# Cross attention: weighted sums in two visits of six tiles, statistics moved among and behind the maxima, two key projections issued one item ahead

**Trace summary.** One profiled execution on the slowest core, in us unless ns is written; L12 is line 12 of the kernel. 1 busy time (PEld: TensorE's weight loads), 2 busy tenths in 40 slices (PEclk: granted clock), 3 DMA queues, 4 the chain that ended last, 5 costly groups with the idle time before them and its releaser, 6 DMA issues. The chain is left out here.

```text
span 1984.1 us, 57062 instructions
## 1 busy us (share of the span) xinstructions
PE 1765.1 (89%) x20836; PEld 1389.2 (70%) x20836; DVE 1361.9 (69%) x3027; ACT 1155.5 (58%) x1501; POOL 639.7 (32%) x577
## 2 busy tenths in 40 slices
PE   5677569999999999999999569999999999999995
PEld 4444347777777777777777448777778777788874
DVE  3478477777777777777775346667666666767755
ACT  2255436666656666666666546666666666666653
POOL 1388454444444444444440111111111111111103
PEclk9899779999999999999999879999999999999997
DMA  2000045555555555555543055666555555556540
GB/s 54 1 0 0 29 114 124 121 119 121 127 124 123 123 125 126 127 127 124 123 107 64 13 134 128 136 132 130 129 128 128 127 127 128 130 130 133 124 91 19
DMA packets 92241, 206.97 MB, mean 104 GB/s; under 512 B 53532, under 2 KB 59452, under 8 KB 92156
## 3 DMA queue, kind: packets, MB, share of 16 engines
q1 hardware_dynamic: 90188, 204.85, 46.0%
q10 hardware_dynamic: 1968, 0.96, 0.2%
HBM read 51.83 MB, written 0.92 MB: 27 GB/s over the span
## 5 line engine op out<-in xcount | busy, mean ns | idle before, releaser
L938 DVE TENSOR_REDUCE c_part_max<-ps 128x1 f32<-128x500 f32 x1344 | 839.1, 671 | 330.9 <-PE ps L1051 330.8
L971 ACT ACTIVATE c_probs<-ps 125x896 f32<-125x896 f32 x768 | 697.0, 917 | 336.2 <-PE ps L1075 245.6
L1051 PE MATMUL ps<-c_k_hi,c_q_blk 128*128 128x500 f32 x1344 | 533.0, 444 | 27.5 <-DVE c_k_lo L929 22.5
L1075 PEld LDWEIGHTS ps<-c_q_op,c_k_op 103*125 103x125 f32 x3072 | 454.6, 190 | 116.5 <-issue 65.1
L1075 PE MATMUL ps<-c_q_op,c_k_op 103*125 103x224 f32 x3072 | 498.6, 285 | 12.7 <-DMA c_k_op<-c_k_hi 9.0
L875 POOL TENSOR_TENSOR c_q_op<-c_q_parts,quad_mask 96x224 fp32r<-96x224 f32 x256 | 136.0, 560 | 962.8 <-DMA c_q_parts<-oT_all 655.5
L1091 PE MATMUL ps<-c_probs,c_v_op 125*32 125x168 f32 (+1 forms) x12288 | 376.7, 263 | 1.0 <-ACT c_probs L971 1.0
L1091 PEld LDWEIGHTS ps<-c_probs,c_v_op 125*32 125x32 f32 x12288 | 298.8, 110 | 73.7 <-issue 15.6
L1051 PEld LDWEIGHTS ps<-c_k_hi,c_q_blk 128*128 128x128 f32 x1344 | 229.4, 189 | 105.9 <-DVE c_part_max L938 47.1
L1063 PEld LDWEIGHTS ps<-wv,c_ctxT 128*125 128x125 f32 x1536 | 187.6, 187 | 5.2
L1032 PE MATMUL ps<-c_ctxT,wk 128*128 128x500 f32 x384 | 189.9, 605 | 0.5 <-ACT c_ctxT L978 0.5
(11 more groups left out here) (139 smaller groups left out, 1455.5 us busy)
## 6 DMA issues: line engine op xcount, KB each, us to landing
c_k_op<-c_k_hi SPq DMA_DIRECT2D x512, 187.5 KB, 5.1
c_raw<-in_ctx_dram SPq DMA_DIRECT2D x64, 750.0 KB
c_k_op<-c_k_lo SPq DMA_DIRECT2D x256, 187.5 KB, 5.1
c_q_parts<-q_hi SPq DMA_DIRECT2D x512, 7.0 KB, 3.7
c_q_parts<-oT_all SPq DMA_DIRECT2D x256, 7.0 KB, 2.3
x_all<-in_x_dram SPq DMA_DIRECT2D x1, 896.0 KB
out_dram<-p_yb SPq DMA_DIRECT2D x8, 112.0 KB, 1.8
w<-in_L_xattn_ff_w_dram ACTq DMA_DIRECT2D x1, 256.0 KB
```

Of the source, the lines that this page charges most:

```text
L938: nc.vector.tensor_reduce(part_max[:, i // 3, i % 3:i % 3 + 1], ps[:, 4 + i % 3, 0:JB], AX.X, ALU.max).then_inc(m["max_done"], 1)
L971: nc.scalar.activation(probs[n % NB][:, :].rearrange("p (a n) -> p a n", a=2), ps[0:JP, 2 * k:2 * k + 2, 0:2 * GT], ACT.Exp).then_inc(m["s ...
L1051: nc.tensor.matmul(ps[:, 4 + a, 0:JB], rows, k_hi[:, JB * a:JB * a + JB], start=True, stop=True).then_inc(m["max_scored"], 1)
L1075: mm = nc.tensor.matmul(ps[0:JP, 2 * k + g // 2, GT * (g % 2):GT * (g % 2) + GT], k_op[u][:, g, JP * n:JP * n + JP], q_op[u][:, g, :, :].r ...
```

**Timings so far.**

- time, median of 3 runs: 1985.56 us (1984.71 to 1985.84)
- profiled execution: 1985.82 us, span 1984.1 us
- mean granted TensorE clock: 0.965
- PE busy: 1765.1 us, 89%
- DVE busy: 1361.9 us, 69%
- ACT busy: 1155.5 us, 58%
- POOL busy: 639.7 us, 32%
- 230 to 980 us (layer 0's cross attention): PE 683.17 of 750.00, DVE 573.44, ACT 443.91
- 1050 to 1930 us (layer 1's): PE 824.21 of 880.00, DVE 570.81, ACT 550.07
- DVE maxima (TENSOR_REDUCE, line 938): 1344, 671 ns each
- ACT exponentials (line 971): 768, 917 ns each
- PE key projections (line 1032): 384 matmuls, 605 ns each

**Reference program.**

```python
# layer 0: xs = layernorm(ctx) * g + b;  layer 1: xs = ctx
k2, v2 = split(xs @ wkv)                                   # [1500, 128] each
wei  = softmax(einsum('bhtd,bhjd->bhtj', heads(q), heads(k2)) * scale)   # 16 x 56 x 1500
out  = einsum('bhtj,bhjd->bhtd', wei, heads(v2))
```

**Modification.** The number of `probs` buffers goes from 4 to 8. PE issues the weighted sums of an item in two visits, tiles 0 to 5 in its own step and 6 to 11 near the start of the next, instead of six visits of two. The projections of key parts 0 and 1 for item b+2, with their two reads by ACT and DVE, are issued at the end of step b instead of at the start of step b+1, and the two transposes of the context are set apart. DVE takes the row statistics (two buffers now) in three places: among the maxima, before and after `maxima_rows`. Scores, maxima and value projections get another order.

```diff
--- before.py
+++ after.py
@@ -47,7 +47,7 @@
 UT = TOK // NU
 UP = UT // PT
 UB = B // NU
-NB = 4
+NB = 8
 EPS = 1e-5
 MASKED = -1e30
 
@@ -776,7 +776,7 @@
 
     raw = [sb(f"raw{u}", [JP, NT, C]) for u in range(2)]
     xhat = [sb(f"xhat{u}", [JP, NT, C]) for u in range(2)] if layer == 0 else raw
-    stats = sb("stats", [JP, NT, 6])
+    stats = [sb(f"stats{u}", [JP, NT, 6]) for u in range(2)]
     mv = sb("mv", [JP, NT, 2])
     ve = sb("ve", [JP, NT])
     rstd = sb("rstd", [JP, NT])
@@ -815,10 +815,10 @@
 
 
     PROLOGUE_SLOTS, ITEM_SLOTS = 6, 16
-    TILE_SLOT = [0, 1, 2, 3, 5, 7, 8, 9, 10, 11, 12, 14]
-    VALUES_SLOT = [4, 6]
-    CTX_SLOT = [13, 15]
-    NO_CTX_SLOT = TILE_SLOT[:11] + [13]
+    TILE_SLOT = [0, 1, 2, 3, 4, 6, 7, 9, 10, 12, 13, 14]
+    VALUES_SLOT = [5, 8]
+    CTX_SLOT = [11, 15]
+    NO_CTX_SLOT = TILE_SLOT[:9] + [11, 12, 13]
 
     def slot(b, k):
 
@@ -910,14 +910,14 @@
         if tiles[0] == 0:
             dve.wait_ge(*loaded(q, u))
         for n in tiles:
-            nc.vector.bn_stats(stats[:, n, :], raw[u][:, n, :]).then_inc(m["stat"], 1)
-
-    def variances(dve, q, first):
+            nc.vector.bn_stats(stats[u][:, n, :], raw[u][:, n, :]).then_inc(m["stat"], 1)
+
+    def variances(dve, q, u, first):
         if not first:
             dve.wait_ge(m["normed"], q)
         wait_alone(dve, m["gates"], m["stat"], NT * (q + 1))
         for n in range(NT):
-            nc.vector.bn_aggr(mv[:, n, :], stats[:, n, :]).then_inc(m["aggr"], 1)
+            nc.vector.bn_aggr(mv[:, n, :], stats[u][:, n, :]).then_inc(m["aggr"], 1)
         dve.wait_ge(m["aggr"], NT * (q + 1))
         nc.vector.tensor_scalar(ve[:, :], mv[:, :, 1], EPS, None, ALU.add).then_inc(m["ve_done"], 1)
 
@@ -968,7 +968,7 @@
         if n >= NB or not first:
             act.wait_ge(m["summed"], NT * b + n + 1 - NB)
         k = tile_slot(b, n, kind)[1]
-        nc.scalar.activation(probs[n % NB][:, :].rearrange("p (a n) -> p a n", a=2),
+        nc.scalar.activation(probs[(NT * u + n) % NB][:, :].rearrange("p (a n) -> p a n", a=2),
                              ps[0:JP, 2 * k:2 * k + 2, 0:2 * GT], ACT.Exp).then_inc(m["slot_read"], 1)
 
     def read_ctxT(act, q, part, k):
@@ -1090,15 +1090,14 @@
             for g in range(G):
                 mm = nc.tensor.matmul(ps[32 * g:32 * g + 32, 7, c0:c1],
                                       v_op[u][:, n, GH * VH * g + v0:GH * VH * g + v0 + 32],
-                                      probs[n % NB][:, GT * g + c0:GT * g + c1],
+                                      probs[(NT * u + n) % NB][:, GT * g + c0:GT * g + c1],
                                       start=(n == 0 and c0 == 0), stop=(n == NT - 1), skip_group_check=True)
         mm.then_inc(m["summed"], 1)
 
 
-    EARLY_TILES, LATE_TILES = range(0, 6), range(6, NT)
 
     def tensor_step(pe, b, u, first, kind):
-        prepare = kind != "last"
+        prepare, ahead = kind != "last", kind == "full"
         done = iter(range(NM))
 
         def maxima(count):
@@ -1106,110 +1105,110 @@
                 for _ in range(count):
                     score_for_max(pe, b + 1, 1 - u, next(done))
 
-        if prepare:
-            project_keys(pe, b + 1, 0, 1 - u, False)
-            project_keys(pe, b + 1, 1, 1 - u, False)
         score(pe, b, u, 0, kind)
         if prepare:
             project_keys(pe, b + 1, 2, 1 - u, False)
+        maxima(1)
         score(pe, b, u, 1, kind)
-        maxima(2)
         score(pe, b, u, 2, kind)
         if not first:
-            for n in range(10, NT):
+            for n in range(6, NT):
                 weighted_sum(pe, b - 1, 1 - u, n, "no context" if kind == "last" else "full")
+        score(pe, b, u, 3, kind)
         maxima(2)
-        score(pe, b, u, 3, kind)
+        score(pe, b, u, 4, kind)
         maxima(2)
         if prepare:
             project_values(pe, b + 1, 0, (slot(b, VALUES_SLOT[0]), VALUES_SLOT[0] % 2), False)
         maxima(2)
-        score(pe, b, u, 4, kind)
-        for n in range(0, 2):
-            weighted_sum(pe, b, u, n, kind)
+        score(pe, b, u, 5, kind)
+        maxima(2)
+        score(pe, b, u, 6, kind)
         maxima(1)
         if prepare:
             project_values(pe, b + 1, 1, (slot(b, VALUES_SLOT[1]), VALUES_SLOT[1] % 2), False)
-        maxima(1)
-        score(pe, b, u, 5, kind)
-        for n in range(2, 4):
+        maxima(2)
+        score(pe, b, u, 7, kind)
+        score(pe, b, u, 8, kind)
+        maxima(3)
+        for n in range(0, 6):
             weighted_sum(pe, b, u, n, kind)
         maxima(2)
-        score(pe, b, u, 6, kind)
-        maxima(1)
-        score(pe, b, u, 7, kind)
-        for n in range(4, 6):
-            weighted_sum(pe, b, u, n, kind)
-        maxima(2)
-        score(pe, b, u, 8, kind)
+        if ahead:
+            transpose_ctx(pe, b + 2, u, 0, (slot(b, CTX_SLOT[0]), CTX_SLOT[0] % 2), False)
         maxima(2)
         score(pe, b, u, 9, kind)
-        for n in range(6, 8):
-            weighted_sum(pe, b, u, n, kind)
         maxima(2)
         score(pe, b, u, 10, kind)
-        maxima(1)
-        for n in range(8, 10):
-            weighted_sum(pe, b, u, n, kind)
-        if kind == "full":
-            transpose_ctx(pe, b + 2, u, 0, (slot(b, CTX_SLOT[0]), CTX_SLOT[0] % 2), False)
-        maxima(1)
+        if ahead:
+            project_keys(pe, b + 2, 0, u, False)
         score(pe, b, u, 11, kind)
-        if kind == "full":
-            transpose_ctx(pe, b + 2, u, 1, (slot(b, CTX_SLOT[1]), CTX_SLOT[1] % 2), False)
         if prepare:
             turn_maxima(pe, b + 1)
+        if ahead:
+            transpose_ctx(pe, b + 2, u, 1, (slot(b, CTX_SLOT[1]), CTX_SLOT[1] % 2), False)
+            project_keys(pe, b + 2, 1, u, False)
         assert not prepare or next(done, None) is None
 
     def scalar_step(act, b, u, first, kind):
-        prepare = kind != "last"
-        if prepare:
-            high_keys(act, b + 1, 0, False)
-            high_keys(act, b + 1, 1, False)
+        prepare, ahead = kind != "last", kind == "full"
         exponential(act, b, u, 0, kind, first)
         if prepare:
             high_keys(act, b + 1, 2, False)
-        for n in range(1, 4):
+        for n in range(1, 5):
             exponential(act, b, u, n, kind, first)
         if prepare:
             read_values(act, b + 1, 1 - u, 0, VALUES_SLOT[0] % 2, first)
-        exponential(act, b, u, 4, kind, first)
+        for n in range(5, 7):
+            exponential(act, b, u, n, kind, first)
         if prepare:
             read_values(act, b + 1, 1 - u, 1, VALUES_SLOT[1] % 2, first)
-        for n in range(5, 11):
+        for n in range(7, 9):
             exponential(act, b, u, n, kind, first)
-        if kind == "full":
+        if ahead:
             read_ctxT(act, b + 2, 0, CTX_SLOT[0] % 2)
+        for n in range(9, 11):
+            exponential(act, b, u, n, kind, first)
+        if ahead:
+            high_keys(act, b + 2, 0, False)
         exponential(act, b, u, 11, kind, first)
-        if kind == "full":
+        if ahead:
             read_ctxT(act, b + 2, 1, CTX_SLOT[1] % 2)
+            high_keys(act, b + 2, 1, False)
 
     def vector_step(dve, b, u, first, kind, more):
-        prepare, ahead = kind != "last", kind == "full" and layer == 0
+        prepare, ahead = kind != "last", kind == "full"
+
+        def statistics_ahead(tiles):
+            if more and layer == 0:
+                row_statistics(dve, b + 3, 1 - u, tiles)
+
+        def maxima(tiles):
+            if prepare:
+                for i in tiles:
+                    maximum(dve, b + 1, i, False)
+
         if prepare:
-            low_keys(dve, b + 1, 0, False)
-        if ahead:
-            row_statistics(dve, b + 2, u, LATE_TILES)
-        if prepare:
-            low_keys(dve, b + 1, 1, False)
             low_keys(dve, b + 1, 2, False)
-        if ahead:
-            variances(dve, b + 2, False)
-        if prepare:
-            for i in range(NM):
-                if i == 5 and not first:
-                    read_sums(dve, b - 1, 1 - u)
-                maximum(dve, b + 1, i, False)
-        elif not first:
+        maxima(range(0, 1))
+        if ahead and layer == 0:
+            variances(dve, b + 2, u, False)
+        maxima(range(1, 12))
+        if not first:
             read_sums(dve, b - 1, 1 - u)
+        maxima(range(12, 13))
+        statistics_ahead(range(0, 3))
+        maxima(range(13, NM))
         if prepare:
             join_maxima(dve, b + 1, False)
-        if layer == 0 and more:
-            row_statistics(dve, b + 3, 1 - u, EARLY_TILES[0:3])
+        statistics_ahead(range(3, 5))
         if prepare:
             maxima_rows(dve, b + 1, 1 - u, first)
-        if layer == 0 and more:
-            row_statistics(dve, b + 3, 1 - u, EARLY_TILES[3:6])
+        if ahead:
+            low_keys(dve, b + 2, 0, False)
+        statistics_ahead(range(5, NT))
+        if ahead:
```

(13 more changed lines are left out.)

**Estimate beforehand.** TensorE was taken to set the pace in both cross attentions. Savings of 0.9 us an item in layer 1 and 1.8 in layer 0, 32 items each, gave 29 + 58 = 87 us, less 20 for waits: 1920 us, range 1885 to 1960.

**After the run.** Change in run time: -6.0%.

The changed kernel takes 1867.4 us (median of 4, 1860.37 to 1870.62) against 1985.13 us for the kernel before in the same rounds (median of 4). The ratio is 0.9403, interval 0.9374 to 0.9432: 118 us faster, outside the range of 1885 to 1960 and nearly twice the forecast gain of 65.

A forecast was written before the change was run, and what follows sets the result against it.

The forecast's parts named there:

- all three named sources: TensorE's item step: second transpose's wait 0.43 us, four of six sum visits 0.64 us, layer 0's second maximum 0.9 us.
- 20 us taken off for waits for VectorE: Both layers: deducted for new waits, as VectorE needs 1.3 us for two maxima and long sums leave it three banks of work.
- the keys one item ahead: Layer 0: two key parts ready one item ahead cut the second maximum's delay from 1.16 to about 0.25 us.
- Four fewer visits to the weighted sums: TensorE, both layers: four of six visits go, each about 0.08 us to enter and as much to leave, 0.64 us.
- the guess that leaving costs as much as entering: TensorE's visits to the sums: entering read as about 0.08 us from score times, leaving estimated at as much.
- The second maximum's wait in layer 0: Layer 0: second maximum starts 1.16 us after the first, waiting for low keys behind six row statistics; removal worth 0.9 us.
- The wait of the second transpose: TensorE, both layers: no longer one score tile behind the first, it loses its 0.43 us wait for ScalarE's read.
- a key projection and a transpose standing alone: TensorE, each item: one of each now stands among scores and maxima, costing 2 x 0.08 = 0.16 us.
- The forecast's slower case, 2005 us: Long visits starve VectorE twice an item, maxima then hold TensorE; 1.3 us lost beyond layer 1's savings; slower's chance 0.06.

**Why the prediction was wrong.**

The forecast was 1920 us, a gain of 65; the change gained 118. In the profiled executions 83 us fell in layer 0's cross attention and 40 in layer 1's. By item that is 2.8 us in layer 0, where the forecast's terms came to 1.8 ahead of what it took off, and 1.3 in layer 1, where they came to 0.9. It was right that TensorE sets the pace in both layers (busy 95% of 400 us in the middle of layer 0 before, 99% after) and that all three named sources exist. The main cause of the measured gain is the cost of the visits that are gone: with the sums put back into six visits of two tiles and everything else kept, the kernel took 1928.6 us instead of 1867.4, 61 us or half of the gain, evenly in both layers. The second cause lies in layer 0 alone: its second maximum no longer waits for VectorE, which is worth 0.9 us an item or 29 us.

What failed are sizes of terms: a visit at 0.16 us instead of 0.28 (20 us of the 53 by which the forecast fell short), 20 us taken off for waits for VectorE that did not come, and the keys one item ahead, put at nothing but layer 0's wait, whose reversal costs 28 us. In layer 0 a second share of slow maxima was overlooked as well.

- **Four fewer visits to the weighted sums: found, but too small.** The forecast gave 0.16 us a visit, 0.64 us an item. Put back, they cost 1.1 us an item, 0.28 a visit. The failed step is the guess that leaving costs as much as entering, 0.08 us. Entering was read rightly: a score between maxima takes 0.43 us, and 0.53 where a visit follows it. Inside a visit, 32 instructions (two tiles) take 0.90 us and 96 (six tiles) take 2.44, so two tiles are worth 0.77 and the rest, 0.13, is fixed. And a piece behind a visit pays too: a score takes 0.53 us behind one and 0.63 between two. The trace shows the weighted sums with weights of 125*32, and the scores and maxima around them with 103*125 and 128*128. The Trainium skill, TensorEngine Tiling (Array Packing), Key Properties, says that changing the tiling mode drains TensorE; by that rule each visit would have such a change at its start and at its end, and the fixed cost of 0.28 us a visit measured here agrees with that. No run separates the tiling from the type of the operands, but the traces say something on it: the value projections are full-width and, like the sums, show as two instructions a matmul. A lone maximum took 0.24 us ahead of them and 0.33 ahead of a visit, so the type alone does not explain the cost of entering; behind them it took 0.31 and behind a visit 0.33, so on leaving the two are not told apart.
- **The second maximum's wait in layer 0: size right, reason not shown.** The forecast named 0.9 us an item, to be gained since two key parts are ready one item ahead. With the keys moved back the kernel took 1895.6 us, and with the six statistics back between the low key parts too 1889.9 us, and in neither did layer 0's maxima slow down (5.8 and 6.0 us an item, against 7.4 before the change). With the second maximum put ahead of the early sums on top of that, it took 1935.3 us, a 0.64 us wait for the low keys returned, and layer 0 paid 0.9 us an item that layer 1 did not. So it is enough that TensorE now asks for one maximum, not two, before 3.9 us of scores and sums; VectorE's lag runs out beside them. No run has the second maximum early and the keys still one item ahead, so whether the forecast's reason would have been enough as well stays open.
- **Layer 0 gained 0.5 us more an item in its maxima than that.** They went from 7.41 to 6.10 us, against a rise of 0.13 in layer 1: 1.4 us, of which the early second maximum brings back 0.9. The other 0.5 lay in the two pairs of maxima behind the first visit, which took 0.91 and 0.74 us in layer 0 and 0.56 and 0.61 in layer 1, while VectorE took five maxima in a row without a gap. The forecast has no term for it. With the second maximum early again it did not return, as single maxima between scores had replaced those pairs; no run isolates it.
- **The wait of the second transpose: there, but exchanged for another.** The forecast counted 0.43 us an item. That wait lengthened the score ahead of the transpose by 0.6 us, yet with the end of TensorE's step as before the change the kernel took 1879.3 us, a loss of 12 us or 0.2 an item. The separation brings a new wait of 0.4 us ahead of the first score of an item, 0.16 to 0.32 of it shown as idle time, and the forecast had no term for it. The 0.16 us that it counted for a key projection and a transpose standing alone does not show: transposes cost 1.21 us an item apart and 1.27 close together, and a lone key projection 0.85 us, as one of a pair.
- **The keys one item ahead: a gain not foreseen.** Moved back, they cost 28 us (22 with the statistics moved too). The key projection between the last two scores fills TensorE while VectorE ends its maxima; without it the turn of the maxima waited 0.37 us in every item, in both layers.
- **The 20 us taken off for waits on VectorE did not come.** VectorE at 670 ns a maximum did not hold TensorE up behind the long visits; TensorE's idle time ahead of maxima fell from 27.5 to 5.0 us. The place of the statistics, put back alone, was worth 2 us (1869.7).

The forecast's slower case, 2005 us, does not follow exactly from its terms: 1.3 us lost an item less 0.9 saved is 0.4, and over 32 items in two layers 26 us, about 2011. The maxima behind the long visits did not wait for VectorE, so the case did not occur.

The reversals do not simply add up: 61, 28, 12 and 29 us for the second maximum make 130, more than the gain of 118. That an edit at one end of a step also changes how long another wait has to run out would explain it, but was not isolated.

**What to carry to other kernels.**

On an engine that is busy 95% of the time, look at start-to-start distances of each kind of work by its neighbours: a fixed cost of switching can hide in busy time, and then few long visits beat many short ones when buffers allow it. When a lagging engine feeds the pacing one, first move what is asked of it behind work that needs nothing from it; here this was worth 0.9 us an item, and once it was done, putting the lagging engine's statistics back where they stood cost 2 us of 1867. Fill the time in which one engine joins its results with a piece of the other's work that is independent of them. And try an order's parts by reversal, because a wait that goes in one place may come back in another.

**What the runs showed that was not expected.**

- Short pieces cost by their neighbours: a lone maximum took 0.24 us between scores and value projections, 0.33 ahead of or behind a visit of sums, and 0.42 between two visits, with no wait shown.
- A wait of 0.43 us, which lengthens the score ahead of it by 0.6 in all, came back whole and cost the item only 0.2 us, since another wait of 0.4 us went.
- Eight tiles of sums took 3.20 us, six 2.44 and two 0.90: 0.38 us a tile on top of a fixed 0.13, over the whole range.
